# Four down groups issued ahead of a block of seven products instead of between them

## The diff under test

The four down groups of the first unit for quarter 2 leave the block `b` = 2 and are issued as a run of four, after the last ordinary group and ahead of the two splits of `pairs`, the join of tile 4 and the block. Their four additions move with them in VectorE's order. The block then has no down groups between its products. The joins and all other steps keep their places.

```diff
     for step, _ in enumerate(gate(BASE, 3)):
         if step % 2 == 0:
             join(step // 2)
+    early = pair_down(0, 2)
+    for _ in early:
+        pass
     do("pair split", "T3", gate_end[BASE])
     do("pair split", "T4", None)
     join(4)
...
     for b in range(2, 8):
         u = b // 2
-        downs = pair_down(u - 1, 2 + b % 2)
+        downs = pair_down(u - 1, 2 + b % 2) if b > 2 else early
         for p in block(b, (1, 5, 6, 2, 7, 3, 4)):
```

## The program it belongs to

```python
x = hidden_states.reshape(-1, 512)                 # 2048 tokens
routed = ...                                       # two of eight experts for each token
shared = (silu(x @ w_sh_gate) * (x @ w_sh_up)) @ w_sh_down    # inner size 1024
out = layernorm(x + routed + shared)
```

## The kernel as it stood

| what | value |
| --- | --- |
| time, median of 3 | 696.09 us (695.78 to 697.63) |
| the profiled execution, time and span | 695.84 us, span 694.0 us |
| TensorE busy | 662.5 us (95%) |
| VectorE, ScalarE, GpSimd busy | 457.5, 313.2, 308.0 us |
| TensorE busy, 560 to 575 us | 8.88 of 15.00 us |
| VectorE busy, 600 to 610, 610 to 620 and 620 to 640 us | 8.01, 9.13 and 16.95 us |
| granted clock, 569 to 571, 571 to 573, 573 to 576 us | 1.00, 0.73, 0.50 |
| granted clock, 576 to 585 and 585 to 587 us | 0.50 and 0.86 |
| TensorE idle ahead of a VectorE addition that ended at about 635.4 us | 0.33 us |

### Its profile

One profiled execution on the slowest core, in us unless ns is written; L12 is line 12 of the kernel. 1 busy time (PEld: TensorE's weight loads), 2 busy tenths in 40 slices (PEclk: granted clock), 3 DMA queues, 4 the chain that ended last, 5 costly groups with the idle time before them and its releaser, 6 DMA issues.

```text
span 694.0 us, 16580 instructions
## 1 busy us (share of the span) xinstructions
PE 662.5 (95%) x6792; PEld 527.6 (76%) x6792; DVE 457.5 (66%) x796; ACT 313.2 (45%) x544; POOL 308.0 (44%) x314
## 2 busy tenths in 40 slices
PE   9999999999999999999999999999999977999993
PEld 7767777677777777878887888888887865887882
DVE  6874954967745562598845654455457876788875
ACT  5243543454554531421133655665567533354523
POOL 0757567577555341011024443543353354565714
PEclk9999999999999999999999999999999996999997
DMA  8213235132624241100265577864679444423313
GB/s 280 93 28 95 65 98 140 51 111 80 206 90 112 79 140 47 30 1 0 70 226 161 184 242 274 299 215 155 225 256 351 167 115 116 133 77 120 95 45 121
DMA packets 66575, 93.53 MB, mean 135 GB/s; under 512 B 17024, under 2 KB 32128, under 8 KB 66496
## 3 DMA queue, kind: packets, MB, share of 16 engines
q1 hardware_dynamic: 60816, 73.81, 32.3%
q0 software_dynamic: 5680, 18.62, 9.6%
HBM read 68.61 MB, written 23.79 MB: 133 GB/s over the span
## 4 chain that ended last, share of the span: by engine, by line
PE 66%; DVE 15%; POOL 7%; issue 7%; ACT 4%; DMA 1%; DVEq 0%; POOLq 0%; ACTq 0%
PE bank L1343 8%; PE bank L1194 6%; PE zbank L1417 6%; PE wbank L1417 6%; PE bank L1454 6%; PE zbank L1331 4%; PE bank L1249 4%; PE zbank L1302 3%; PE wbank L1302 3%; PE wbank L1331 3%; PE zbank L1430 2%; PE bank L1302 2%; PE wbank L1228 2%; PE zbank L1212 2%; POOL za L2035 2%
## 5 line engine op out<-in xcount | busy, mean ns | idle before, releaser
L2067 POOL TENSOR_TENSOR xl<-RAW,xh 128x1024 fp32r<-128x1024 f32 x23 | 56.3, 2449 | 122.2 <-ACT xh L1874 122.1
L1950 ACT ACTIVATE ah<-sg 128x512 fp32r<-128x512 f32 x36 | 22.7, 632 | 113.7 <-DVE sg L1605 113.7
L2084 POOL DMA_INDIRECT xg<-x1d,idxu x39 | 42.1, 1079 | 71.1 <-DVE idxu L1002 41.3
L1595 DVE TENSOR_TENSOR GL<-RAW,GH 128x1024 fp32r<-128x1024 f32 x36 | 43.3, 1225 | 11.0 <-ACT GH L1869 9.5
L2109 POOL DMA_INDIRECT xg<-yd,SI x32 | 32.9, 1027 | 36.1 <-DVE x L1729 30.5
L1194 PE MATMUL bank<-xh,GH 128*128 128x512 f32 x112 | 47.8, 427 | 0.8 <-DVE kS L1495 0.8
L1681 DVE TENSOR_TENSOR x<-bank,x 128x512 f32<-128x512 f32 x64 | 42.5, 682 | 8.4 <-PE bank L1343 8.3
L1343 PE MATMUL bank<-xh,ah 128*128 128x512 f32 x112 | 45.5, 406 | 1.9 <-DVE x L1681 1.0
L1194 PE MATMUL bank<-xl,GH 128*128 128x512 f32 x112 | 44.2, 394 | 0.2
L1343 PE MATMUL bank<-xl,ah 128*128 128x512 f32 x112 | 44.2, 394 | 0.0
L1343 PE MATMUL bank<-xh,al 128*128 128x512 f32 x112 | 44.1, 394 | 0.0
(11 more groups left out here) (366 smaller groups left out, 1991.4 us busy)
## 6 DMA issues: line engine op xcount, KB each, us to landing
RAW<-in_wgu SPq DMA_DIRECT2D x13, 1024.0 KB, 6.1
yd<-RAW SPq DMA_DIRECT2D x39, 256.0 KB, 5.1
RAW<-in_wsgu SPq DMA_DIRECT2D x14, 512.0 KB, 5.2
RAW<-in_wd SPq DMA_DIRECT2D x13, 512.0 KB, 5.9
xr<-in_xT SPq DMA_DIRECT2D x16, 256.0 KB, 4.3
x<-in_xtok SPq DMA_DIRECT2D x16, 256.0 KB, 4.0
x1d<-x SPq DMA_DIRECT2D x16, 256.0 KB, 2.8
RAW<-in_wsd SPq DMA_DIRECT2D x8, 512.0 KB, 4.4
```

The lines of the kernel that those rows point to most:

```text
L1595: e.tensor_tensor(GL[:, w % 2, k:k + 2, :], gate_raw(w, k), GH[:, w % 2, k:k + 2, :].bitcast(F32), ALU.subtract).then_inc(*mark("low", "g" ...
L2067: e.tensor_tensor(DL[:, w % 2, :, :], draw[:, raw_of(w), :, :], DH[:, w % 2, :, :].bitcast(F32), ALU.subtract).then_inc(*mark("low p", "d" ...
L2084: e.indirect_dma_start(place(s), None, x1d, bass.IndirectOffsetOnAxis(ap=idxu[:, LINES[s]:LINES[s] + 1], axis=0)).then_inc(*mark(f"dma xg{ ...
```

## On the chip

New time over old: 0.9972, so close to no change.

The changed kernel takes 693.49 us (median of 11 runs, 691.99 to 694.96) against 695.72 us for the kernel before, measured beside it (11 runs, 693.60 to 697.63): a ratio of 0.9972, 95% interval 0.9960 to 0.9985. The gain is 2.2 us by the medians and 2.0 us by the means.

What follows compares the result with a forecast made beforehand. TensorE bounds the block, nearly full VectorE what follows until 635 us. With 5.5 us moved out and the third product 2.2 later, the block ends 3.4 earlier; some 2.5 reaches the end: 696.1 - 2.5 = 693.6 us, range 691.2 to 695.9.

Steps and rivals of the forecast that it cites:

- The work moved: Block `b` = 2: 5.5 us of down groups go into TensorE's 7.17 us hole; the second product still starts at about 576.
- The additions ahead of the T3 split: VectorE's four additions, 2.5 us in all, delay ScalarE's copy and the block's third product by 2.2 us; TensorE idles about 5.
- The clock: It falls in TensorE's wait after the second product and stays low about 5 us more, as long as before.
- What reaches the end: Block ends 3.4 us earlier, near 592 instead of 595.3; some 2.5 us of it reaches the kernel's end.
- VectorE was to stand 1.5 us ahead at the block's end: VectorE follows less well than TensorE, as half-clock products delay its first activation: about 1.5 us ahead where the block ends.
- a slack of about 1.1 us: VectorE's small slack in the next block, about 1.1 us, lets some 2.5 us reach the end.
- The strongest rival of the prediction: Clock low through the whole block, third activation a microsecond later, VectorE passes it on: 697.0 us; no separate chance given.

## Looking back

### Why the prediction was right, and where it was off

**The main cause.** Four down groups (the shared expert's last product for four tiles), 24 matmuls and 5.44 us at the full clock, were moved out of the block `b` = 2 to just ahead of it, where TensorE idled 7.17 us for a multiplication that VectorE makes only behind its joins; the idle time fell to 1.68 us and the work left the path. With filler matmuls (their result is read by nobody) keeping the clock at full in both orders, the old order took 693.73 us and the new one 691.56 us: 2.17 us, as much as the measured gain (695.72 to 693.49 us). From the second product of the block to the last operation, the profiles of these two take 109.56 and 107.35 us.

**The time, near by some luck.** The predicted 693.6 us missed the measured one by 0.1. The gain was predicted as 2.5 us from 696.1; it was 2.2 us from 695.72.

**The work moved, right.** The prediction took 5.5 us of work out of the block, and the block's second product was to start no earlier. In the block the four groups had taken 2.40 + 1.37 + 1.36 + 1.39 = 6.52 us of the chain, the first at the half clock, and the second product still waited for VectorE. One reading was off without harm: the product that ends at 568.9 us ahead of the idle time is the block's own first one, not the last ordinary one, so the four groups delay it too.

**The additions ahead of the T3 split (VectorE's split of one of the sums that the block multiplies): right where it was worked out, too large as a price.** A third product 2.2 us later and a wait of about 5 us were predicted; it came 2.05 us later, after 4.92 us of idle time. But the prediction counted this as lost, and at the kernel's end most of it is not. With the clock held, the four additions put back between the products and GpSimd kept from running beside VectorE, the third product came 2 us earlier and the kernel took 691.29 us (five runs, two of them at 690.1 and 690.4), against 691.56 with the additions early and the clock held: 0.3 us by the medians, 0.7 by the means and by the profiles. VectorE has the same four additions to make in either order, and what it makes early it does not make between the products. Its last multiplication of the block began 16.8 us after the second product with the additions early and 15.7 with them back, so about half of TensorE's 2 us had gone by then.

**The clock: the fall right, its price right by the medians only.** It was expected to fall in the new wait and to be low for about 5 us; it was at half from before 584 us until about 589, for twelve matmuls, 5.46 us instead of 2.72. The prediction set this stretch equal in length to the one in which the old order's clock stayed low, and gave neither a term in its sum. Filling the holes with matmuls that nobody reads took the medians from 695.7 to 693.7 us in the old order and from 693.5 (693.0 in a second set of runs) to 691.6 us in the new: 1.9 us, and 1.9 or 1.4. Between these medians the clock is not the source of the gain. The old order's figure is a mixture, though. In eight of 22 executions its mean clock was 0.990 or more and its median 693.9 us, near the 693.7 with the holes filled; in the fourteen others it was lower and the median 696.1. Against the first kind the changed kernel, whose clock fell to 0.989 to 0.991 in every execution, gains 0.4 us (0.9 by the second set), against the second 2.6 (3.1). The prediction read its rows from an execution of the second kind (0.983).

**What reaches the end, near in sum, off in its parts.** The block's end came 3.15 us earlier (3.4 predicted), from 6.52 of work taken out, less 2.05 for the later third product, less 1.3 for a fourth and fifth product that now met the half clock. Then VectorE was to stand 1.5 us ahead at the block's end, and a slack of about 1.1 us behind it was to let 2.5 us through. VectorE began the block's last multiplication only 1.0 us ahead: this term was sized too large by half. For the slack no row was given; the trace shows a chain through two engines, as ScalarE's copy for the next block's third product stands behind an activation that waits for that multiplication. The multiplication and the third product in the old order, then the multiplication in the new one:

```profile
596.12 0.68 DVE L1665 TENSOR_TENSOR wbank<-sg,wbank 128x512 f32<-128x512 f32 x1
599.44 0.39 PE L1331 MATMUL zbank<-RH,GH 128*128 128x512 f32 x1
```

```profile
596.44 0.69 DVE L1668 TENSOR_TENSOR wbank<-sg,wbank 128x512 f32<-128x512 f32 x1
```

The third product came 3.32 us after the multiplication in the old order, without a wait, and 1.95 us after it in the new one (598.39 us), waiting for the copy: 1.37 us of slack. The gain was 3.15 us at the next block's first product, 1.0 + 1.37 = 2.37 at its third, 2.26 at the product that VectorE releases at 634.6 us, and 2.19 at the last operation.

**The strongest rival of the prediction**, a clock that stays low through the whole block, did not happen: twelve of the block's last 30 matmuls ran at half, the rest at the full clock but for the one or two at the change.

**What stays open.** With the additions put back between the products and nothing else, the median was 693.12 us, though the one profiled execution took 691.35 (107.67 us from the second product to the last operation, against 109.71 in the changed kernel) and does not show VectorE's subtraction slowed beside GpSimd's. Whether that overlap or the clock took the gain in the others wasn't seen in a trace. Nor was an execution of the old order at the higher mean clock: that its fall of the clock ended there before it could cost anything is a guess. And how much of the 2 us the additions' place is worth, between 0.3 and 0.9 us by the figures here (0.9 between the two fastest runs), is not settled by five runs.

### What to carry to other kernels

Work moved into an engine's idle stretch is worth what the next engine on the chain lets through: here 5.44 us moved, 3.15 at the block's end, 2.2 at the end. Before two orders are compared, find out what the clock costs each of them, by filling the holes with matmuls that nobody reads: here it was 1.9 us by the medians in either, and the order's own 2.17 us stood out only then. Look also whether the runs of a kernel fall into two groups by their mean clock: one profile shows one group only. When a step is shifted by a microsecond, look whether a two-input operation of VectorE now starts inside one of GpSimd's.

### What the runs showed of the hardware that I had not expected

With the additions back between the products and twelve filler matmuls behind the block's second product, a 128x256 fp32 subtraction of VectorE with both inputs in SBUF took 2.58 us when it started 0.42 us after a 128x1024 subtraction of GpSimd, and 0.42 us in the other profiles. When VectorE's started 0.05 us earlier than GpSimd's (587.18 and 587.23 us, in the changed kernel with the hole filled), VectorE's took 0.42 and GpSimd's 2.62 instead of 2.40:

```profile
587.18 0.42 DVE L1638 TENSOR_TENSOR GL<-RAW,GH 128x256 fp32r<-128x256 f32 x1
587.23 2.62 POOL L2084 TENSOR_TENSOR GL<-GL_,GH 128x1024 fp32r<-128x1024 f32 x1 [0.23 <-ACT GH L1905]
```

Making GpSimd wait took the kernel from 693.89 to 691.29 us. The trace of the kernel before holds a case too, ahead of the change: a 128x512 fp32 subtraction of VectorE took 2.40 us beside GpSimd's, and three more of the same form, later, took 1.89 us together:

```profile
551.42 2.40 POOL L2071 TENSOR_TENSOR GL<-GL_,GH 128x1024 fp32r<-128x1024 f32 x1 [6.11 <-DMA yd<-RAW]
551.97 2.40 DVE L1587 TENSOR_TENSOR XL<-XL_,XH 128x512 fp32r<-128x512 f32 x1 [0.78 <-ACT XH L1860]
556.27 1.89 DVE L1587 TENSOR_TENSOR XL<-XL_,XH 128x512 fp32r<-128x512 f32 x3
```

The Trainium skill, "SBUF — State Buffer", section "SBUF: two separate sides", calls the pair of ports that the two engines share an exclusive lock: the operation that starts first keeps it for its whole length, and VectorE's needs it when it has two SBUF inputs and GpSimd's reads SBUF. This case's traces agree with it in both directions: the one that started second was lengthened, by 2.16 us where that was VectorE's and by 0.22 where it was GpSimd's.

Filler matmuls also narrowed the scatter. The kernel before ranged over 4.2 us in 22 runs (693.41 to 697.63, mean clock 0.984 to 0.991), and over 1.2 us in ten with its holes filled (693.32 to 694.51, clock 0.994 to 0.995).
